# Layer normalisation applied by ScalarE, layer-1 weights split off VectorE, halved up blocks and a new order of work

## What was changed

The rows of all four normalisations are made by ScalarE as `rs * x - mean * rs`, for which GpSimd makes a second column. The split of layer 1's attention weights is taken from VectorE: high parts by ScalarE, low parts by GpSimd, in fewer and wider instructions; the gate's weights lie with them. The small constants come in one DMA of 1.6 KB per partition, weights and x in layouts that are contiguous per partition. `pe_up` does one half (gate or up) per call. Two rope sums go from GpSimd to VectorE. All four lists are put in a new order: the fillers written down are 47 where they were 84, and around layer 1's attention the calls differ as shown at the end.

```diff
+        def ln_scale_m(pool, S, s):
+            w = slice(NT * s, NT * s + NT)
+            pool.wait_ge(S.ln_mv, NT * s + NT)
+            plain(pool)
+            nc.gpsimd.tensor_scalar(rs[:, w], mv[:, w, 1], EPS, None, ALU.add).then_inc(S.ln_rs, 1)
+            nc.gpsimd.tensor_scalar(nmr[:, w], mv[:, w, 0], -1.0, None, ALU.mult).then_inc(S.ln_rs, 1)
+            pool.wait_ge(S.ln_rs, 4 * s + 2)
+            nc.gpsimd.tensor_tensor(rs[:, w], rs[:, w], half[:, w], ALU.pow).then_inc(S.ln_rs, 1)
+            pool.wait_ge(S.ln_rs, 4 * s + 3)
+            nc.gpsimd.tensor_tensor(nmr[:, w], nmr[:, w], rs[:, w], ALU.mult).then_inc(S.ln_rs, 1)
+        def act_ln(act, S, s):
+            act.wait_ge(S.ln_rs, 4 * s + 4)
+            for j in range(NT * s, NT * s + NT):
+                nc.scalar.activation(xn[:, j, :], x[:, j, :], ACT.Identity, bias=nmr[:, j:j + 1],
+                                     scale=rs[:, j:j + 1]).then_inc(S.xn, 1)
...
-        def layer1_hi(dve):
+        def layer1_hi(act):
...
-                nc.vector.tensor_copy(dst, src)
-            nc.vector.tensor_copy(wg_hi[:, :], gate_raw[:, :])
-            for dst, src in zip(bias_parts(0, P), (bq_sum[:, :], bias_raw[:, E:E + P], bias_raw[:, E + P:2 * E + P])):
-                cp = nc.vector.tensor_copy(dst, src)
+                nc.scalar.copy(dst, src)
+            nc.scalar.copy(bias[:, :], bias_cols).then_inc(setup.hi1, 1)
...
-        def layer1_lo(dve):
+        def layer1_lo(pool):
...
 # scalar: in front of A0.act_exp(act, 0, 0, ...)
+            weights_hi(act, 4)
+            layer1_hi(act)
+            A0.act_v(act, 1, 2)
...
 # vector: between the rope of sequence 1 and the first row maxima
-            A0.v_rope(dve, 1, 1, 0)
-            layer1_hi(dve)
-            A0.v_max(dve, 0, 0, 2)
+            A0.v_rope(dve, 1, 1, 6)
+            dve.wait_ge(setup.pool_init, 1)
+            A0.v_max(dve, 0, 0, 3)
...
 # tensor: layer 1's attention of sequence 0, and what follows it
-            A1.pe_main(pe, 0, 1, 0, 5)
-            F0.pe_down(pe, 1, 6, 6)
-            F0.pe_down(pe, 1, 7, 6)
-            keep_busy(pe, 9)
-            A1.pe_av(pe, 0, 0, 2)
-            keep_busy(pe, 3)
-            A1.pe_oN(pe, 0, 1)
-            keep_busy(pe, 5)
-            A1.pe_oT(pe, 0, 3)
-            pe_xT(pe, A1, 1, 4)
-            A1.pe_out(pe, 0, 0)
-            A1.pe_proj(pe, 1, 5, 0, 3 * A1.A.QC, A1.qk_ps)
-            keep_busy(pe, 11)
-            pe_xT(pe, F1, 0, 6)
+            F0.pe_up(pe, 1, 5, 0, 1)
+            F0.pe_up(pe, 1, 5, 1, 1)
+            A1.pe_main(pe, 0, 0, 2, 5)
+            A1.pe_main(pe, 0, 1, 6, 3)
+            F0.pe_up(pe, 1, 6, 0, 0)
+            F0.pe_up(pe, 1, 6, 1, 0)
+            F0.pe_up(pe, 1, 7, 0, 2)
+            F0.pe_up(pe, 1, 7, 1, 2)
+            A1.pe_av(pe, 0, 0, 1)
+            F0.pe_down(pe, 1, 4, 4)
+            A1.pe_oN(pe, 0, 5)
+            F0.pe_down(pe, 1, 5, 4)
+            F0.pe_down(pe, 1, 6, 4)
+            A1.pe_oT(pe, 0, 6)
+            F0.pe_down(pe, 1, 7, 4)
+            A1.pe_out(pe, 0, 3)
+            keep_busy(pe, 14)
+            pe_xT(pe, A1, 1, 0)
+            keep_busy(pe, 3)
+            pe_xT(pe, F1, 0, 1)
+            A1.pe_proj(pe, 1, 2, 0, 3 * A1.A.QC, A1.qk_ps)
...
 # outside the functions: x, out and the weights are laid out by partition on the host
-    out = nc.dram_tensor("out", (NSEQ, T, E), F32, kind="ExternalOutput").ap()
+    out = nc.dram_tensor("out", (P, TILES, E), F32, kind="ExternalOutput").ap()
```

More of the change, by code:

```diff
@@ L27 @@
 EPS = 1e-5
+CONSTS = 2 * P + 2 * NT * HD + HEADS0 + 64
 MASK = -1e30
@@ L496, in act_exp @@
                 if L == 0 and s == 0 and u == 0:
-                    act.wait_ge(setup.lo1, 1)
+                    act.wait_ge(setup.sum1, 1)
                     act.wait_ge(S.dup_lo, 4)
+                if L == 0 and s == 0 and u == 6:
+                    act.wait_ge(setup.w_lo, 4)
+                    act.wait_ge(setup.lo1, 2)
                 if L == 0 and s and u % 6 < 2:
@@ L728, in v_wT, with pe_up @@
                                         R.wT[0:NEXP, :].bitcast(F32), ALU.subtract).then_inc(S.wT_lo, 1)
-            def pe_up(pe, s, m, bank):
-                if m == 0:
+            def pe_up(pe, s, m, n, bank):
+                if m == 0 and n == 0:
                     pe.wait_ge(S.xT_lo, s + 1)
-                if s == 0:
+                if s == 0 and n == 0:
                     pe.wait_ge(wf.lo, first + m + 1)
                 slot = slot_of(first + m)
[L739 to L748, removed]
+                o = ps[bank][:, n * T:(n + 1) * T]
+                for c in range(NC):
+                    c0 = (n * NC + c) * P
+                    wh, wl = (w[:, slot, c0:c0 + P] for w in (wff_hi, wff_lo))
+                    xh, xl = (t[:, s, c * T:(c + 1) * T] for t in (xT_hi, xT_lo))
+                    pe.matmul(o, wh, xh, start=(c == 0), stop=False)
+                    pe.matmul(o, wh, xl, start=False, stop=False)
+                    mm = pe.matmul(o, wl, xh, start=False, stop=(c == NC - 1))
+                if n:
+                    mm.then_inc(S.up_ps, 1)
             def pe_w(pe, s, m, bank):
@@ new lines, in layer1_lo @@
+        def layer1_lo(pool):
+            pool.wait_ge(setup.hi1, 1)
+            for dst, src, hi in zip(layer1_parts(wat_lo), (stage1[:, :, 0:NK1], stage1_o), layer1_parts(wat_hi)):
+                sub = nc.gpsimd.tensor_tensor(dst, src, hi.bitcast(F32), ALU.subtract)
+            sub.then_inc(setup.lo1, 1)
+            pool.wait_ge(setup.lo1, 1)
+            low = bias[32:64, :]
+            nc.gpsimd.tensor_tensor(low, bias_cols[32:64, :], low.bitcast(F32), ALU.subtract).then_inc(setup.lo1, 1)
+            pool.wait_ge(setup.lo1, 2)
@@ L984, in _ @@
[L984 to L993, removed]
@@ new lines, in _ @@
+            sp.dma_start(x[:, NT:, :], x_in[:, NT:, :]).then_inc(setup.x_in[1], 16)
+            for b in (2, 3):
+                sp.dma_start(w0_part(raw0, b), w_at0[:, b, :, :]).then_inc(setup.w_raw[b], 16)
+            weights_in(sp, 0)
+            sp.dma_start(raw_q, wq1).then_inc(setup.raw1, 16)
+            sp.dma_start(stage1[:, :, 4 * HD:NK1], w_kvg1).then_inc(setup.raw1, 16)
+            sp.dma_start(stage1_o, wo1).then_inc(setup.raw1, 16)
+            sp.wait_ge(setup.bias_zero, 1)
@@ L998, in _ @@
+            sp.dma_start(bias_raw[0:33:32, 0:E], bq1).then_inc(setup.raw1, 16)
+            sp.dma_start(bias_raw[0:33:32, E + 4 * HD:2 * E + 12 * HD], bkvo1).then_inc(setup.raw1, 16)
+            weights_in(sp, 1)
+            weights_in(sp, 2)
+            for n in range(STAGES, PIECES0 + PIECES1):
+                weights_in(sp, n)
             for s in range(NSEQ):
@@ new lines, in _ @@
+            A0.act_o(act, 1, 1, 5)
+            F0.act_tanh(act, 0, 3, 2)
+            A0.act_oT(act, 1, 5)
+            F0.act_hi(act, 0, 2)
+            F0.act_tanh(act, 0, 4, 6)
+            F0.act_hi(act, 0, 3)
+            F0.act_tanh(act, 0, 5, 1)
+            F0.act_hi(act, 0, 4)
+            F0.act_tanh(act, 0, 6, 4)
+            F0.act_hi(act, 0, 5)
+            F0.act_tanh(act, 0, 7, 5)
+            act_ln(act, F0, 1)
+            F0.act_hi(act, 0, 6)
+            weights_hi(act, 10)
@@ new lines, in _ @@
+            F0.act_hi(act, 0, 7)
+            act_xT(act, F0, 1, 2)
+            F0.act_tanh(act, 1, 0, 6)
+            F0.act_tanh(act, 1, 1, 3)
+            act_ln(act, A1, 0)
+            act_xT(act, A1, 0, 4)
+            F0.act_tanh(act, 1, 2, 1)
+            F0.act_hi(act, 1, 0)
+            F0.act_hi(act, 1, 1)
+            F0.act_tanh(act, 1, 3, 5)
+            A1.act_dup(act, 0, 0, 0)
+            A1.act_dup(act, 0, 0, 1)
+            A1.act_dup(act, 0, 1, 0)
+            A1.act_dup(act, 0, 1, 1)
@@ L1188, in _ @@
+            F0.act_tanh(act, 1, 4, 0)
+            A1.act_v(act, 0, 2)
+            A1.copy_qk(act, "act", 0, 1, 0, 3)
+            F0.act_hi(act, 1, 2)
+            F0.act_hi(act, 1, 3)
+            A1.act_m(act, 0, 3)
+            weights_hi(act, 11)
             weights_hi(act, 12)
-            F0.act_hi(act, 1, 3)
-            F0.act_tanh(act, 1, 4, 3)
+            F0.act_tanh(act, 1, 5, 1)
+            A1.act_exp(act, 0, 0, 2)
+            A1.act_exp(act, 0, 1, 5)
+            A1.act_exp(act, 0, 2, 6)
@@ new lines, in _ @@
+            F0.act_hi(act, 1, 5)
+            F0.act_tanh(act, 1, 6, 0)
+            F0.act_tanh(act, 1, 7, 2)
+            A1.act_o(act, 0, 0, 1)
+            F0.act_hi(act, 1, 6)
+            F0.act_hi(act, 1, 7)
+            A1.act_oT(act, 0, 6)
+            weights_hi(act, 13)
+            act_ln(act, A1, 1)
+            act_ln(act, F1, 0)
+            act_xT(act, A1, 1, 0)
+            act_xT(act, F1, 0, 1)
+            A1.act_v(act, 1, 2)
+            A1.act_dup(act, 1, 0, 1)
+            A1.act_dup(act, 1, 0, 0)
@@ L1329, in _ @@
-            A0.v_max(dve, 1, 3, 6)
-            A0.v_max(dve, 1, 4, 4)
-            A0.v_max(dve, 1, 5, 3)
+            A0.v_max(dve, 0, 8, 4)
```

(190 more changed lines are left out.)

1109 lines of the change are left out of this document (442 added, 667 removed).

## What the kernel has to compute

```python
x = x + _L0_attn_ref(_layernorm(x), wq, wk, wv, wo)
x = x + _L0_ffn_ref(_layernorm(x), w_gate_up, w_down)
x = x + _L1_attn_ref(_layernorm(x), Wq, bq, Wk, bk, Wv, bv, Wo, bo)
x = x + _L1_ffn_ref(_layernorm(x), Wg, W1, W2, W3)

def _layernorm(x, eps=1e-05):
    return (x - mean(x)) / sqrt(var(x) + eps)
def _L0_ffn_ref(h, w_gate_up, w_down):
    gate, up = split(h @ w_gate_up.T)
    return (silu(gate) * up) @ w_down.T
```

## The kernel as it stood

| | before |
|---|---|
| time, median of 3 | 198.7 us |
| the profiled execution: its time, its slowest core's span | 198.67 us, 197.0 us |
| busy: PE, DVE, ACT, POOL | 183.2, 132.4, 89.6, 80.6 us |
| filler matmuls (L187) | 77 in the trace, 24.2 us |
| 10.5 to 30.0 us: busy PE, DVE, ACT, POOL | 17.36, 19.29, 14.14, 16.44 us |
| 32 to 36 us: granted TensorE clock; DVE busy, ACT busy | 0.50; 3.71, 0.00 us |
| 114.39 to 131.72 us: busy PE, DVE, ACT; clock | 15.20, 10.21, 4.68 us; 0.80 |
| 124 to 128 us: granted clock | 0.50 |
| 160 to 180 us: busy PE (169 matmuls); clock | 20.00 us; 1.00 |

### Its profile

The page is one execution under the profiler, slowest core; times in us unless marked ns, Lnnn a source line. Parts: engine busy times, 40 slices in busy tenths (PEclk is TensorE's granted clock), DMA queues, the critical chain, the costliest instruction groups (busy, mean ns, idle before and its releaser), DMA issues.

```text
span 197.0 us, 4060 instructions; the slowest of 8 cores (192.3 to 197.0 us)
## 1 busy us (share of the span) xinstructions
PE 183.2 (93%) x1529; PEld 155.0 (79%) x1538; DVE 132.4 (67%) x321; ACT 89.6 (45%) x196; POOL 80.6 (41%) x85
## 2 busy tenths in 40 slices
PE   7889987999999999999899996999999999999993
PEld 2487853597658599999898954769689999999992
DVE  2499999853584248767879737648664978566451
ACT  2256792099618945242356743040643232433330
POOL 3179597004944790100531699100052331342341
PEclk9999995799999999999999999589999999999999
DMA  4997317200070034000111350000000000001001
GB/s 106 240 267 228 87 39 201 80 5 3 2 213 28 0 94 149 2 3 0 51 51 63 83 159 2 0 0 3 0 0 3 0 2 3 0 0 57 0 0 53
DMA packets 6846, 11.21 MB, mean 57 GB/s; under 512 B 1382, under 2 KB 4268, under 8 KB 6828
## 3 DMA queue, kind: packets, MB, share of 16 engines
q1 hardware_dynamic: 6684, 10.25, 18.7%
q0 software_dynamic: 144, 0.72, 1.3%
HBM read 10.44 MB, written 0.52 MB: 56 GB/s over the span
## 4 chain that ended last, share of the span: by engine, by line
PE 59%; DVE 17%; issue 5%; ACT 3%; POOL 3%; POOLq 0%; DVEq 0%; ACTq 0%
PE bank L745 7%; PE bank L747 6%; PE bank L746 6%; PE bank L187 5%; PE bank L814 4%; PE bank L816 3%; PE bank L815 3%; PE bank L407 3%; PE bank L363 3%; PE bank L335 3%; DVE x_norm L213 3%; PE bank L389 3%; PE bank L349 2%; PE bank L392 2%; DVE negm L550 2%
## 5 line engine op out<-in xcount | busy, mean ns | idle before, releaser
L745 PE MATMUL bank<-xT_hi,wff_hi 128*128 128x256 f32 x152 | 43.7, 288 | 0.0
L746 PE MATMUL bank<-xT_lo,wff_hi 128*128 128x256 f32 x152 | 43.0, 283 | 0.0
L747 PE MATMUL bank<-xT_hi,wff_lo 128*128 128x256 f32 x152 | 42.9, 283 | 0.0
L254 POOL TENSOR_TENSOR wff_lo<-wstage,wff_hi 128x768 fp32r<-128x768 f32 x19 | 35.4, 1881 | 11.8 <-ACT wff_hi L250 11.7
L745 PEld LDWEIGHTS bank<-xT_hi,wff_hi 128*128 128x128 f32 x152 | 29.1, 191 | 0.6 <-ACT prob L508 0.2
L746 PEld LDWEIGHTS bank<-xT_lo,wff_hi 128*128 128x128 f32 x152 | 29.1, 191 | 0.0
L747 PEld LDWEIGHTS bank<-xT_hi,wff_lo 128*128 128x128 f32 x152 | 29.1, 191 | 0.0
L802 POOL TENSOR_TENSOR h_lo<-late,h_hi 128x256 fp32r<-128x256 f32 x22 | 16.2, 741 | 28.0 <-ACT h_hi L779 27.9
L770 ACT ACTIVATE late<-bank 128x256 f32<-128x256 f32 x38 | 14.4, 382 | 28.2 <-PE bank L747 28.1
L779 ACT CAST h_hi<-late 128x256 fp32r<-128x256 f32 x38 | 15.4, 405 | 24.7 <-DVE late L797 14.3
L187 PE MATMUL bank<-idle_operand 128*128 128x512 bf16 x77 | 24.2, 449 | 1.7 <-DVE idle_operand L1284 1.0
(11 more groups left out here) (132 smaller groups left out, 380.7 us busy)
## 6 DMA issues: line engine op xcount, KB each, us to landing
wstage<-w_moe SPq DMA_DIRECT2D x11, 384.0 KB, 3.7
wstage<-w_ff SPq DMA_DIRECT2D x8, 384.0 KB, 3.7
prob<-wqkv SPq DMA_DIRECT2D x3, 256.0 KB, 6.9
sel<-c_sel POOLq DMA_DIRECT2D x1, 704.0 KB, 6.0
x_res<-x_in SPq DMA_DIRECT2D x2, 256.0 KB, 4.8
out<-x_res SPq DMA_DIRECT2D x2, 256.0 KB, 3.0
prob<-wo SPq DMA_DIRECT2D x1, 256.0 KB, 4.8
late<-wq SPq DMA_DIRECT2D x1, 256.0 KB
```

The source lines that it names most:

```text
L254: nc.gpsimd.tensor_tensor(wff_lo[:, slot_of(n), :], wstage[:, n % STAGES, :], wff_hi[:, slot_of(n), :].bitcast(F32), ALU.subtract).then_in ...
L745: pe.matmul(o, wh, xh, start=(c == 0), stop=False)
L746: pe.matmul(o, wh, xl, start=False, stop=False)
L747: mm = pe.matmul(o, wl, xh, start=False, stop=(c == NC - 1))
```

## Measured

Run time went down by 5.0%.

The changed kernel takes 188.69 us (median of 4 runs, 188.54 to 188.79); the kernel before took 198.52 us beside it. The ratio is 0.9497 with a 95% interval of 0.9438 to 0.9555: 9.8 us less, 5% faster.

What follows compares the result with a forecast made beforehand. TensorE's busy time was taken as filler in two stretches where another engine's work ends last. 198.7 - 3.5 - 5.5 + 2 - 1 = 190.7 us; predicted 190.5 us, 8 times in 10 between 185.5 and 197.

Steps and rivals of the forecast that it cites:

- The weight split taken off VectorE: Ahead of the first row maxima: 5.4 us of VectorE on the chain goes to ScalarE, idle 32 to 36 us; net 3.5 us.
- The two rope sums given to VectorE in return: VectorE, nearly full from 10.5 to 30 us, gets two rope sums in exchange, estimated at some 0.9 us each.
- One wait for both normalisations, and real work in place of filler: Between layer 1's two attentions: transposes put together, normalisations waited for once, up blocks brought in; 5.5 us gained.
- the three up blocks: 36 matmuls of 0.12 us, 4.3 us, brought between layer 1's attentions into a stretch that ran at clock 0.80.
- A longer normalisation: GpSimd's part grows by two small operations, about 0.5 us with hand-over; four or so of eight on the chain: 2 us lost.
- ScalarE's single list as a risk: Layer 0's first exponentials wait behind the split, second stretch's gain halved: about 200.5 us; slower by over 1% given 0.07.
- What VectorE gains by losing the rows: Between layer 1's attentions: the rows took VectorE 2.45 us, against about 1 us expected on ScalarE.
- The joined loads and halved blocks: Joined loads and halved up blocks together give 1 us.
- The dense part: From 160 to 180 us TensorE streams without a gap at full clock; new order gains nothing there.

## Afterwards

### Why the prediction was right, and in which steps it was not

The forecast, 190.5 us with a range of 185.5 to 197, held: 188.69 us were measured. That it came so close is in part luck: its terms were off in both directions, the split too large, the stretch between the attentions too small, and the weights came later at the start, not sooner.

**The main cause.** The kernel is 9.8 us faster because the order of the four lists was rebuilt around work that was moved off VectorE; the moved work by itself does not make it faster, and with the rows back on VectorE the new order keeps 1.2% of the 5%. With the weight split and the normalised rows moved, but the old order, loads and tiles kept, the kernel took 203.14 us (ratio 1.0166), slower than before, so the rest of the change is worth 13 us once the work has moved. With everything new but the rows back on VectorE the ratio was 0.9882, where the whole change has 0.9497, so in the new order the rows on ScalarE are worth up to 7.6 us (that kernel kept the longer scale, which VectorE's rows don't need); in the old order the same move cost 7 to 8 us. The largest single step found in the order is the one between layer 1's attentions: with the two transposes taken apart again, as they were before, the changed kernel took 196.18 us, 7.5 us more. The new order with none of the work moved was not run. Nor were the order at the start, the new loads, the two rope sums and the halved blocks separated. For the loads the traces leave little room: from 21.95 us on, where the chain of waits of the kernel before begins, no transfer lies on it, and in the first 20 us the changed kernel is behind.

**The weight split taken off VectorE: right in direction, over-sized.** The prediction netted 3.5 us of the 5.4 us on the chain. Alone in the old order it gave 2.5 us (196.06 against 198.61 us); put back into the new order it cost 1.8 us (190.48 against 188.69 us). What missed is that 5.4 us of VectorE's work were taken as time that the chain gets back. With the split moved alone the first row maximum came only 2.9 us earlier (26.73 against 29.65 us), because VectorE then stood idle for 2.74 us until TensorE's scores were there. The 5.4 us were inflated besides: one of the old copies, of 16 columns, lasted 1.79 us while GpSimd ran its weight splits, and in wider tiles the high parts need 1.3 us of VectorE. On ScalarE they still stand on the chain of the changed kernel, with 1.2 us. The two rope sums given to VectorE in return took 1.43 us beside a subtraction of GpSimd and 0.68 us alone, where 0.9 us each were estimated. The first exponential did come 3.8 us earlier with the split moved alone, and 1.4 us of that were given back by the end.

**One wait for both normalisations, and real work in place of filler: right, and under-sized.** The prediction counted 5.5 us between the two attentions, and no sum of the figures it gave for them (1.45 us of shorter rows, 3.43 us of filler, 4.3 us of up blocks) comes to that. In the two traces the changed kernel's lead grew by 8.9 us there, from 3.3 us at the last residual of layer 0 to 12.2 us at the mixture's first transposed input. Taking the transposes apart cost 7.5 us: the second pair of rows, behind the second attention's ropes, came 4.8 us later, and the rest goes with the clock, which was 0.62 of full speed from 124 to 132 us (0.38 of 8 us is 3.0 us), where the changed kernel kept 1.00 and did 65 matmuls in 8 us, not 37. Taking only the interleaving of the first attention's tail with the feed-forward's down blocks away cost 3.4 us. The two costs are of separate edits and need not add up. The clock was the part left out: the prediction saw 0.80 in that stretch and gave it no term; from 114.39 to 131.72 us the changed kernel had 1.00. What the three up blocks that it wanted to bring in gave by themselves was not tried; in the new list they stand ahead of the first attention's value products, and 14 fillers still stand before the two transposes.

**A longer normalisation: the instructions were sized right, the place in the lists was the larger matter.** GpSimd's part grew from 1.0 us (93.52 to 94.54 us) to 1.6 us (87.61 to 89.20 us), where 0.5 us more was predicted; five of the eight lie on the chain of the changed kernel, where four or so were. But rows on ScalarE have a price that is no instruction's: with the rows alone moved, in the old order, the kernel took 206.88 us. There ScalarE stood still for 3.64 us ahead of the first feed-forward's rows, with six exponentials behind them. With GpSimd's scale put ahead of its causal selections instead, TensorE stood still for 3.1 us, the clock fell to 0.50, and the time was 205.87 us. The prediction named ScalarE's single list as a risk and put that case at 200.5 us, 2 us over the kernel before. Its own terms give less: no gain from the split, half of 5.5 us and 2 us for the longer normalisations make 198.7 - 2.75 + 2 = 197.95 us. In the old order the rows alone were 7 to 8 us over, and with the split beside them 3 us by the ratio. The wait that it named was for the first exponentials, behind the split; the one measured was in the middle of the other sequence's exponentials, behind the rows. In the new list the first attention's output is finished early: its residual is at 55.14 us, ahead of the other sequence's exponentials (62.18 us before, in the middle of them), and ScalarE comes to these rows at 58.85 us without a wait.

**What VectorE gains by losing the rows.** The prediction took 2.45 us against 1 us for one pair. With the rows back on VectorE in the new order, three of the eight pairs lasted 2.2 us beside GpSimd's work instead of 0.73 us; on ScalarE all sixteen tiles took 584 to 604 ns. The Trainium skill says in "SBUF — State Buffer", section "SBUF: two separate sides", that VectorE, in an instruction that uses two ports or has two inputs in SBUF, and GpSimd share a pair of ports under an exclusive lock held for a whole instruction, while ScalarE waits for nobody. With that rule the trace agrees: rows that began at 60.74 us ended at 62.99 us, just behind two selections of GpSimd that ended at 62.85 us. Those 1.5 us in each of three places are 4.5 us. In the traced execution, 5.8 us behind the changed kernel at the last residual, the loss is made in the three stretches that hold them; by the ratio the cost was 7.6 us. Beside them VectorE stood in its list for the scales, 8.3 us in all, of which some may be on the chain (1.8 us ahead of the rows at 60.74 us). How much of the cost is this wait was not separated.

**The joined loads and halved blocks, a gain of 1 us: missed for the loads.** The first weights' cast began at 9.64 us instead of 7.28, and, because ScalarE makes the first rows behind that cast, the first transposes came at 11.4 us instead of 7.1. The clock from 10 to 20 us was 0.66 where it had been 1.00. The new order made that good by the first row maximum (27.30 against 29.65 us). Whether the 200 KB of constants ahead of the weights, or the new layout of the loads, made the weights late was not tried, nor were whole up blocks.

**The dense part: right.** From 160 to 180 us TensorE was busy for 20.00 us before and after, at clock 1.00, with 169 and 171 matmuls.

### What to carry to other kernels

Where each engine works through one list, work moved to a free engine is worth nothing until it stands at the right place in that engine's list and in the lists of what feeds it: the two moves alone cost 1.7%, with a new order they were part of a gain of 5%. Ask also what the engine that is relieved will wait for next: 5.4 us less work in front of the row maxima brought them 2.9 us forward. Look for two waits of the same kind that can be made one, and put real matmuls behind it; count the clock after a gap as part of the gap. When a chain shows small VectorE instructions of odd lengths, read GpSimd's timeline beside it before you price them by their durations.

### What the runs showed of the hardware

- A fp32 tensor_scalar of 128x256 from and to SBUF on VectorE takes 0.41 us in the kernel before, and up to 2.00 us while GpSimd runs a subtraction of 128x768 (1.84 us). With the rows back on VectorE in the new order, two such tiles beside two causal selections took 2.25 us. The same rows on ScalarE take 0.58 to 0.60 us beside the same work.
- With the rows alone moved and the scale ahead of the selections, a stretch of 4 us in which TensorE had 0.57 us of work was followed by 4 us at clock 0.50: a matmul of 256 columns at every 0.21 us instead of 0.12. With the two transposes taken apart, TensorE was busy for 5.49 us of 7, eleven fillers among it, and the clock was 0.62 over the next 8 us all the same.
